# Expert weights loaded during the last slot unit; first tokens in two buffers, a low half on VectorE, query products reordered

### Which function is being tuned?

```python
# x: (16, 112, 256) f32, ctx: (16, 375, 256) f32
x = x + cross_attention(layernorm(x), ctx, ctx, mask)   # 16 heads
x = x + ffn_top2(layernorm(x))                          # 8 experts, top 2
# slot attention: 3 rounds, k and v from ctx
slots = layernorm(x)
kp, vp = rmsnorm(ctx) @ Wk.T, rmsnorm(ctx) @ Wv.T
for _ in range(3):
    q = rmsnorm(slots) @ Wq.T
    attn = softmax(einsum('bkd,bmd->bkm', q, kp) * 256 ** -0.5, axis=-2)
    attn = attn / (attn.sum(-1, keepdims=True) + 1e-6)
    slots = gru_cell(einsum('bkm,bmd->bkd', attn, vp), slots)
x = x + slots
# nearest centroid picks one of 8 experts for each token
y = layernorm(x)
xn = rmsnorm(y, scale)
ids = argmin(dist2(xn, centroids), axis=-1)
a, g = split(xn @ up_w[ids], 2)                         # up_w: (8, 256, 1024)
x = x + y + (a * silu(g)) @ down_w[ids]                 # down_w: (8, 512, 256)
```

### What does the change do?

The sizes of the slot stage's tensors are as before, but those that are not needed after its last unit stand together, and `up` is laid over them. SyncE loads four of its eight experts when the last unit's updates are turned, and the other four when the last gate is done, each ahead of a store of rows. The distances of two groups come before the last unit's transposes on TensorE, and their blocks are kept in spare columns of the weights. In the first unit the second pair of tokens goes to the buffer `un`, the second low half is made by VectorE, and the statistics of the last group come behind the first diagonals instead of ahead of them. All units run the query products in another order, and wait for the low halves only ahead of the two products that need them.

```diff
@@ -1371,7 +1371,8 @@
 
 
 ROUTING = {"scale": [P, D], "cT1": [P, DC, HP], "nx": [S, B], "ratio": [S, B], "dots": [S, NG - 1, GB, E1]}
-ROUTING_SIGNALS = ("s_in", "lnd", "nrm", "nxd", "t_up", "dt_up", "bk_up")
+ROUTING_SIGNALS = ("s_in", "lnd", "nrm", "nxd", "t_up", "dt_up", "bk_up", "u_in")
+EARLY = 4
 
 
 def phase_3(nc, ctx, a, t):
...
@@ -1404,34 +1405,42 @@
     ones = in_row[:, 0:P]
     mhalf = sb("mhalf3", [P, 1])
     rsq, row_ms = t["rsq"], sb("row_ms", [KP, GB * KT])
-    cx = [t["cx0"], sb("cx1", [KP, GB, KT, D + 1])]
-    cT = [t["cT0"], sb("cT1", [P, GB, DC, KEYS])]
     hT = [sb(f"hT{g}", [P, DC, GN]) for g in range(HB)]
-    hs = [[sb(f"h_{part}{g}", [P, DC, GN], F32R) for part in ("hi", "lo")] for g in range(2)]
-    us = [[sb(f"u_{part}{g}", [P, DC, GN], F32R) for part in ("hi", "lo")] for g in range(2)]
     kr = [sb(f"kr{g}", [KP, GB * KT]) for g in range(2)]
     st, mv, tmp = sb("st3", [S, GB, 6]), sb("mv3", [S, 2, GB, 2]), sb("tmp3", [S, 4, GB])
     both, share = sb("both3", [S, 2, GB, 2]), sb("share3", [S, GB])
-    diags = [sb(f"diag_{part}", [S, GN], F32R) for part in ("hi", "lo")]
     halves = [sb(f"root_{part}", [S, GB], F32R) for part in ("hi", "lo")]
     ones_r = sb("ones_r", [S, P], F32R)
     ms, rinv = sb("ms", [S, GB]), sb("rinv", [S, GB])
-    qT = hsq = sb("qT3", [P, DC, GN])
     nm, nb = sb("nm3", [KP, GB, KT]), sb("nb3", [KP, GB, KT])
-    e = sb("e3", [KP, GB, KT, S])
     es, er = sb("es3", [KP, GB, KT]), sb("er3", [KP, GB, KT])
-    uk, un = sb("uk", [S, 2, 2]), sb("un", [S, 2, D])
+    uk = sb("uk", [S, 2, 2])
     tr, tz = sb("tr", [P, DC, GN]), sb("tz", [P, DC, GN])
+
+    with ExitStack() as lent:
+
+        def sb(name, shape, dt=F32):
+            return lent.enter_context(nc.sbuf_tensor(name, shape, dt))
+
+        cx = [t["cx0"], sb("cx1", [KP, GB, KT, D + 1])]
+        cT = [t["cT0"], sb("cT1", [P, GB, DC, KEYS])]
+        e, un = sb("e3", [KP, GB, KT, S]), sb("un", [S, 2, D])
+        qT = hsq = sb("qT3", [P, DC, GN])
+        diags = [sb(f"diag_{part}", [S, GN], F32R) for part in ("hi", "lo")]
+        hs = [[sb(f"h_{part}{g}", [P, DC, GN], F32R) for part in ("hi", "lo")] for g in range(2)]
+        us = [[sb(f"u_{part}{g}", [P, DC, GN], F32R) for part in ("hi", "lo")] for g in range(2)]
+
+    up = t["up"] = t["routes"].enter_context(nc.sbuf_tensor("z_up", [P, E1, DC, 2 * F1], F32, side="right"))
 
     hh, nn = whh[:, :, 0:GN], wih[:, :, 0:GN]
     df = tr
     spread = wq[:].rearrange("p c d -> p (c d)")[:, 0:GN]
     sl = wv[:S]
-    spent = [part[:].rearrange("p i c m -> p (i c m)") for part in cT]
+    spent = cT[0][:].rearrange("p i c m -> p (i c m)")
     xn = [cx[0][:S, b // KT, b % KT, 0:D] for b in range(B - GB)]
-    xnT = [spent[0][:, g * DC * GN:(g + 1) * DC * GN].rearrange("p (c m) -> p c m", c=DC) for g in range(NG - 1)]
-    sq = spent[0][:S, (NG - 1) * DC * GN:(NG - 1) * DC * GN + D]
-    dT = [spent[1][:, g * S:(g + 1) * S] for g in range(NG - 1)]
+    xnT = [spent[:, g * DC * GN:(g + 1) * DC * GN].rearrange("p (c m) -> p c m", c=DC) for g in range(NG - 1)]
+    sq = spent[:S, (NG - 1) * DC * GN:(NG - 1) * DC * GN + D]
+    dT = [wih[:, 0, GN:GN + S], wih[:, 1, GN:GN + S], whh[:, 0, GN:GN + S]]
 
     pq, pg, pc, pu = (psum(n, [P, 2, 512]) for n in ("pq", "pg", "pc", "pu"))
 
@@ -1460,6 +1469,9 @@
     def last_unit(g):
         return g // 2 * 2 * ROUNDS + 2 * (ROUNDS - 1) + g % 2
 
+    def slot_rows(n, j):
+        return un if (n, j) == (0, 1) else sl
+
     def later(n):
 
         return n // (2 * ROUNDS) * 2 * (ROUNDS - 1) + n % (2 * ROUNDS) - 1
@@ -1484,8 +1496,8 @@
         return [(kind, c, k + off) for k in PERIODS for kind, c, off in order
                 if {"sl": is_first, "ss": is_later, "fin": is_last}.get(kind, is_unit)(k + off)]
 
-    AHEAD = (("tx", 0, 0), ("tx", 1, 0), ("tx", 0, 1), ("tx", 1, 1))
-    BEHIND = (("dt", 0, 0), ("dt", 0, 1), ("tx", 0, 2), ("tx", 1, 2), ("bk", 0, 0), ("bk", 0, 1), ("dt", 0, 2), ("bk", 0, 2))
+    AHEAD = (("tx", 0, 0), ("tx", 1, 0), ("tx", 0, 1), ("tx", 1, 1), ("dt", 0, 0), ("dt", 0, 1))
+    BEHIND = (("tx", 0, 2), ("tx", 1, 2), ("bk", 0, 0), ("bk", 0, 1), ("dt", 0, 2), ("bk", 0, 2))
     PQ = pieces(PQ_ORDER)
     PQ = {piece: i for i, piece in enumerate((*PQ[:-2], *AHEAD, *PQ[-2:], *BEHIND))}
     PG = {piece: i for i, piece in enumerate(pieces(PG_ORDER))}
@@ -1535,6 +1547,14 @@
             sp.wait_ge(u_pe, GB * (last_unit(g - 2) + 1))
             load(g)
         for g in range(NG):
+            if g == 2:
+                sp.wait_ge(x_pe, GB * UNITS)
+                for x in range(EARLY):
+                    sp.dma_start(up[:, x], a["up"][x].rearrange("(c p) n -> p c n", p=P)).then_inc(u_in, 16)
+            if g == 3:
+                sp.wait_ge(*pg_done("z", 1, UNITS - 1))
+                for x in range(EARLY, E1):
+                    sp.dma_start(up[:, x], a["up"][x].rearrange("(c p) n -> p c n", p=P)).then_inc(u_in, 16)
             sp.wait_ge(rt_up, LATE + 3 * (g + 1))
             sp.dma_start(t["x_rows"][g * GB * S:(g + 1) * GB * S, :].rearrange("(b s) d -> s b d", b=GB),
                          x_ext[:, g * GB:(g + 1) * GB, :]).then_inc(t["rows_out"], 16)
@@ -1553,11 +1573,11 @@
         def slots(n, j):
             if not is_first(n):
                 return
-            out = begin_q("sl", j, n)
+            out, rows = begin_q("sl", j, n), slot_rows(n, j)
             pe.wait_ge(sl_n, 2 * group(n) + j + 1)
             for c in range(DC):
                 for q in range(2):
-                    m = pe.transpose(out[:, (2 * c + q) * S:(2 * c + q + 1) * S], sl[:, q, c * P:(c + 1) * P], ident[:S, :S])
+                    m = pe.transpose(out[:, (2 * c + q) * S:(2 * c + q + 1) * S], rows[:, q, c * P:(c + 1) * P], ident[:S, :S])
             m.then_inc(pq_pe, 1)
 
         def sums(n):
@@ -1582,9 +1602,11 @@
             if not is_unit(n):
                 return
             out = begin_q("q", o, n)
-            pe.wait_ge(lo_up, DC * (n + 1))
-            terms = [(c, *xy) for c in range(DC) for xy in passes]
+            pe.wait_ge(hi_up, DC * (n + 1))
+            terms = [(c, x, y) for x, y in ((0, 0), (1, 0), (0, 1)) for c in range(DC)]
             for i, (c, x, y) in enumerate(terms):
+                if (c, y) == (0, 1):
+                    pe.wait_ge(lo_up, DC * (n + 1))
                 m = pe.matmul(out[:, 0:GN], wqk[x][:, c, o * P:(o + 1) * P], hs[n % 2][y][:, c, :],
                               start=(i == 0), stop=(i == len(terms) - 1))
             m.then_inc(pq_pe, 1)
@@ -1860,15 +1882,15 @@
         def slots(n, j):
             if not is_first(n):
                 return
-            g = group(n)
-            if 2 * g + j:
+            g, rows = group(n), slot_rows(n, j)
+            if g:
                 before = ("sl", 0, n) if j else ("sl", 1, [m for m in range(n) if is_first(m)][-1])
                 dve.wait_ge(*pq_done(*before))
             if g == NG - 1 and j == 0:
                 dve.wait_ge(rt_up, LATE)
             for q in range(2):
                 b = g * GB + 2 * j + q
-                m = dve.tensor_scalar(sl[:, q, :], x_all[:, b, :], mean[:, b:b + 1], roots[:, 0, b:b + 1], ALU.subtract, ALU.mult)
+                m = dve.tensor_scalar(rows[:, q, :], x_all[:, b, :], mean[:, b:b + 1], roots[:, 0, b:b + 1], ALU.subtract, ALU.mult)
             m.then_inc(sl_n, 1)
 
         def mean_squares(n):
@@ -2020,6 +2042,10 @@
                 dve.wait_ge(sq_up, DC * (later(n) - 1) + c + 1)
             dve.scalar_tensor_tensor(out=hT[group(n) % HB][:, c, :], in0=tz[:, c, :], scalar=0.5, in1=nn[:, c, :],
                                      op0=ALU.mult, op1=ALU.add).then_inc(h_up, 1)
+
+        def first_low():
+            dve.wait_ge(hi_up, 2)
+            dve.tensor_tensor(hs[0][1][:, 1, :], hT[0][:, 1, :], hs[0][0][:, 1, :].bitcast(F32), ALU.subtract).then_inc(lo_up, 1)
 
         def late_statistics():
             for i in range(GB):
@@ -2071,6 +2097,9 @@
             hidden_n(n - 1, 1)
             finish(n - 2, 0)
             diagonal(n)
+            if n == 0:
+                first_low()
+                late_statistics()
             finish(n - 2, 1)
             if n == UNITS:
                 dve.wait_ge(s_in, 32)
@@ -2137,8 +2166,6 @@
             update_hi(n, 2)
             update_hi(n, 3)
             update_lo(n, 2)
-            if n == -1:
-                late_statistics()
 
     @block.gpsimd
     def _(pool):
@@ -2153,7 +2180,7 @@
             pool.tensor_copy(cx[g % 2][:, :, :, D], row_rms[:, at].rearrange("p (i t) -> p i t", i=GB)).then_inc(km_up, 1)
 
         def low(n, c):
-            if not is_unit(n):
+            if not is_unit(n) or (n, c) == (0, 1):
                 return
             pool.wait_ge(hi_up, DC * n + c + 1)
             hi, lo = hs[n % 2]
...
@@ -2311,8 +2338,6 @@
 
     @block.sync
     def _(sp):
-        for e in range(E1):
```

(10 more changed lines are left out.)

### What does the profiler show before the change?

The page is one execution under the profiler, slowest core; times in us unless marked ns, Lnnn a source line. Parts: engine busy times, 40 slices in busy tenths (PEclk is TensorE's granted clock), DMA queues, the critical chain, the costliest instruction groups (busy, mean ns, idle before and its releaser), DMA issues. The chain is left out here.

```text
span 987.6 us, 23720 instructions
## 1 busy us (share of the span) xinstructions
PE 919.9 (93%) x7955; PEld 821.9 (83%) x7955; DVE 738.4 (75%) x2233; ACT 554.2 (56%) x1522; POOL 466.2 (47%) x641
## 2 busy tenths in 40 slices
PE   3999999999999998996999999999999997299997
PEld 3788888888888787995888989989899885299996
DVE  3789999999998675876577777887777776545553
ACT  1888888888888677663334443334433336154441
POOL 8676777677765576773122122222122213334542
PEclk9999999999999899997999999999999996599999
DMA  9301000100000021226300004400000002811110
GB/s 265 110 20 37 19 20 20 37 20 20 20 21 1 24 73 63 78 81 175 127 1 1 1 1 126 131 15 20 1 1 1 1 1 69 337 37 43 41 38 8
DMA packets 39545, 51.96 MB, mean 53 GB/s; under 512 B 6028, under 2 KB 35489, under 8 KB 39427
## 3 DMA queue, kind: packets, MB, share of 16 engines
q1 hardware_dynamic: 37410, 45.82, 14.9%
q0 software_dynamic: 2016, 4.64, 1.7%
HBM read 46.74 MB, written 4.62 MB: 52 GB/s over the span
## 5 line engine op out<-in xcount | busy, mean ns | idle before, releaser
L626 ACT ACTIVATE cx<-cT,nmax 112x375 f32<-112x375 f32 x256 | 153.3, 601 | 10.7 <-DVE nmax L822 8.1
L814 DVE CUSTOM_DVE_ANT_0 cT<-ps,maskf 112x375 f32<-112x375 f32 x256 | 128.0, 541 | 8.3 <-PE ps L341 7.6
L354 PE MATMUL pt<-ident,cx 112*125 112x112 f32 x768 | 122.6, 283 | 3.3 <-DVE eT L830 1.7
L354 PEld LDWEIGHTS pt<-ident,cx 112*125 112x125 f32 x768 | 100.6, 187 | 26.4 <-issue 17.6
L2180 POOL TENSOR_TENSOR tr<-hT,wihT 128x448 f32<-128x448 f32 x24 | 27.6, 1151 | 182.7 <-ACT wihT L1796 182.7
L1769 ACT ACTIVATE e<-pc,nb,kr 125x112 f32<-125x112 f32 x144 | 62.1, 442 | 52.7 <-DVE nb L1926 52.7
L2358 PEld LDWEIGHTS e_ph<-e_xT,e_wt 128*128 128x128 f32 x672 | 79.6, 195 | 3.2 <-ACT e_wt L2437 2.2
L2358 PE MATMUL e_ph<-e_xT,e_wt 128*128 128x128 f32 x672 | 80.0, 278 | 1.7 <-ACT e_wt L2437 1.1
L940 DVE SCALAR_TENSOR_TENSOR x_ext<-ps,gates,x_ext 112x256 f32<-112x256 f32 x128 | 52.8, 477 | 24.7 <-PE ps L516 24.5
L1603 PEld LDWEIGHTS pc<-qT,cT 128*125 128x125 f32 x576 | 68.2, 189 | 3.3 <-ACT e L1769 1.2
L1614 PE MATMUL pu<-cx,e 125*112 125x257 f32 x288 | 69.9, 382 | 0.3
(11 more groups left out here) (367 smaller groups left out, 2742.6 us busy)
## 6 DMA issues: line engine op xcount, KB each, us to landing
e_up<-in_up_dram SPq DMA_DIRECT2D x8, 1024.0 KB, 12.1
ctxT<-in_ctxT_dram SPq DMA_DIRECT2D x16, 375.0 KB, 3.0
cx<-in_ctx_dram SPq DMA_DIRECT2D x48, 125.0 KB
cT<-in_ctxT_dram SPq DMA_DIRECT2D x16, 375.0 KB
rows<-in_ctx_dram SPq DMA_DIRECT2D x12, 375.0 KB
down<-in_down_dram SPq DMA_DIRECT2D x8, 512.0 KB, 6.9
down<-in_w_dram SPq DMA_DIRECT2D x2, 1024.0 KB, 12.3
x_rows<-x_ext SPq DMA_DIRECT2D x4, 455.0 KB, 3.6
```

The lines of the kernel that those rows point to most:

```text
L354: m = pe.transpose(pt[:KP, j % 2, kt * S:(kt + 1) * S], ex[:, i % RING, kt * KP:(kt + 1) * KP], ident[:S, :S])
L626: act.activation(ex[:, i % RING, :], sm[:, i % RING, :], ACT.Exp, bias=nmax[par][:, i % H:i % H + 1], accum_out=esum[par][:, h:h + 1]).the ...
L814: dve.tensor_tensor_reduce(sm[:, i % RING, :], ps[:S, j, 0:KEYS], maskf[par][:], 1.0, -3.4028234e38, ALU.mult, ALU.max, mx[par][:, i % H:i ...
```

### What were the times without the change?

| what | value |
|---|---|
| median of 3 runs | 988.63 us (987.83 to 988.63) |
| the profiled execution, its span | 989.34 us, 987.6 us |
| PE, DVE, ACT, POOL busy | 93%, 75%, 56%, 47% |
| 449 to 455 us: PE busy, granted clock | 3.14 of 6 us, 0.50 |
| 455 to 462 us: PE busy, granted clock | 6.67 of 7 us, 0.73 |
| 820 to 835 us: PE busy, granted clock | 9.91 of 15 us, 0.63 |
| 845 to 853 us: PE busy, granted clock, DMA | 1.74 of 8 us, 0.50, 412 GB/s |
| 874 to 980 us: PE busy, granted clock | 105.26 of 106 us, 1.00 |
| idle time of ACT ahead of its first weight copy at 860.14, waiting for `up` | 16.15 us |

### Faster or slower?

The edit saved 0.81% of the run time.

The kernel after takes 980.60 us in the median (978.93 to 980.76) against 988.63 us (987.83 to 988.77) before: a ratio of 0.9919, 95% interval 0.9901 to 0.9937, or 8.0 us less. A fourth execution of it, at a mean granted clock of 0.748 where the others had 0.974 to 0.977, took 1158.23 us; 980.60 us is the median with it counted, and the median of the three others is 980.44 us. The profiled execution took 978.93 us, the shortest, against 989.34 us before; its span is 977.2 us against 987.6 us.

The account below looks back on a forecast made before the run. The prediction took the slot stage's steady part as bound by TensorE, so gains come only at its first unit, its end and the expert start: 3.1 + 2.7 + 2.8 = 8.6 us, 988.6 - 8.6 = 980.0 us, range 976.5 to 984.0.

Parts of the forecast that it names:

- First unit: Slot stage's first unit: first query product at 451.2 instead of 454.32, 3.1 us gained, nearly all of it kept.
- End of the slot stage: Slot stage's end: ScalarE's chain ends over 3 us earlier, GpSimd's end, perhaps 0.4 us later, sets the barrier; gain about 2.7 us.
- Expert start: Expert loop's start: with weights loaded during the last unit, the first gather takes 3.2 us instead of 6.0; gain 2.8 us.
- The way to the other side: Last unit: instructions or last rows' store stay behind one 10 us load half, giving 990 us; chance of slower 0.03.

### Why was the prediction right, and where one of its steps was not?

**The outcome.** The forecast was 980.0 us; 980.6 us were measured, 8.0 us less than before. The main cause is that three waits ahead of TensorE are shorter, all outside the steady units (those between the first scores and the end of the slot stage): the first scores of the slot stage come 3.4 us earlier, the barrier at its end 3.6 us earlier, and the first expert product 3.4 us earlier (26.00 us to 22.61 us after the third block's start). With the edits of the first unit put back the kernel took 983.5 us, with the old order of TensorE's products at the stage's end 983.4 us, and with the expert weights loaded in the third block again 985.9 us.

**First unit, 3.1 us forecast.** The step was that the products which need only high halves can start before the low halves are there, after tokens that no longer wait for a buffer. They started 3.90 us after the block's start instead of 7.37, and the scores 3.37 us earlier. With everything of the first unit put back the kernel took 983.49 us; with only the order of the products put back the scores came 1.2 us later, so the two buffers, the second low half on VectorE and the later statistics together give the other 2.2 us; they were not taken apart.

**End of the slot stage, 2.7 us forecast.** The step was that ScalarE's chain leaves the barrier, and that GpSimd's end, which then sets it, comes 0.4 us later through the longer TensorE order. The first half held; the second had the wrong sign. GpSimd's last instruction came 10.84 us after the first transposes of rows instead of 11.29 (827.86 - 817.02, 831.59 - 820.30): 0.45 us earlier. The distance products of two groups now run ahead of the last state's transposes; they fill the 1.66 us in which TensorE had waited for the last state, and the granted clock over 15 us from the first transposes of rows was 0.84 of the full 2.4 GHz instead of 0.63. The eight transposes of the last state ran at the full clock and took 1.06 us; before, right behind the wait of 1.66 us, they ran at half of it, 1.2 GHz, and took 1.93. With the products alone put back behind, they ran at half the clock and took 1.93 us again, the clock of the stretch was 0.63, the stretch was 15.69 us, and GpSimd's last instruction came 11.30 us after the first transposes. The term was 3.6 us instead of 2.7: the 0.4 us that did not come and the 0.45 us gained make up the difference.

The windows of the kernel after, of the one with the products put back, and of the kernel before (its eight transposes alone); in the first two the stretch stands first and the eight transposes second: busy time of PE, PEld, DVE, ACT and POOL, then granted clock, DMA share and GB/s.

```profile
817.00:832.00 15.00, 8.97 (x96) 6.50 (x94) 9.81 (x29) 9.67 (x31) 5.68 (x16) 0.84 0.85 314
821.25:822.31 1.06, 1.06 (x8) 0.81 (x8) 0.40 (x1) 0.94 (x4) 0.00 (x0) 1.00 1.02 417
```

```profile
816.30:832.00 15.70, 9.71 (x84) 6.68 (x82) 7.97 (x22) 7.47 (x22) 3.07 (x5) 0.63 0.80 300
820.56:822.49 1.93, 1.93 (x12) 1.59 (x16) 0.78 (x2) 0.00 (x0) 0.00 (x0) 0.50 1.03 420
```

```profile
824.52:826.45 1.93, 1.93 (x12) 1.59 (x16) 0.78 (x2) 0.00 (x0) 0.00 (x0) 0.50 0.00 0
```

**Expert start, 2.8 us forecast.** The step was that the first gather is slow because the weight load occupies the DMA engines. It went from 6.02 to 3.19 us, 2.83 us. The normalisation behind it, on VectorE, took 0.48 us instead of 1.05, 0.57 us more: 3.4 us in all. That last part is not the load's: the instruction took 0.48 us also with the loads put back into the third block. The rows at the end of this document show it meeting a GpSimd instruction; these 0.57 us may be luck. That traffic is the cause, and not the late weights, was shown with the weights loaded early and 8 MB copied elsewhere in their place: with packets of 4 KB, as the load has them, the gather took 7.2 us and the kernel 983.98 us; with the copy in 128 packets of 64 KB it took 12.3 us and the kernel 988.64 us. The Trainium skill, in "DMA: Bandwidth & Descriptors", section "Queues, rings and completion order", says that a DMA engine takes turns between its queues packet by packet. By that rule a gather waits longer behind larger packets, and these two runs agree in the direction. They do not show the mechanism: packets 16 times as large made the gather 9.1 us longer than in the kernel after, where the small ones made it 4.0 us longer.

**What the sum did not say.** It added the last two terms as if each stood alone. They do not: before, the weights were there 24.2 us after the third block's start, ahead of the first product at 26.0 us; with the loads alone put back, they were there at 27.8 us and became the limit. That kernel took 985.91 us, 5.3 us more than the kernel after, where the expert start had gained only 3.4 us between the traces before and after; TensorE idled 4.06 us until the first weight copy, instead of 0.61. Why the load came 3.6 us later is open: it was issued 1.0 us behind the store of the last rows instead of 4.2. From the first transposes of rows to the first expert product, the order of the distance products is worth 3.5 us with early weights and 0.7 us with late ones, in one trace each. The sum held because the change makes both edits.

**The way to the other side** was that bulk traffic beside the last unit, in two halves of about 10 us each, holds up instructions or the last store for 10 us. It did not happen, though the halves took 14.5 and 14.3 us from the first issue to the last landing (803.35 to 817.82 and 817.21 to 831.53): the weights lay ready 15 us ahead of their first use at 846.96, the stores of rows took 6.2 us to land in the median instead of 3.6, but the gathers waited for no store, and while the first half loaded (806 to 812 us, 414 GB/s) TensorE was busy all 6.00 us at the full clock.

**What the medians say beyond the traces.** The profiled executions differ by 10.4 us, the medians by 8.0 us. 0.6 us lie ahead of the second block, which is the same in both, and the profiled execution of the kernel after was the shortest of its kernel, 1.7 us under the median, while that of the kernel before, 989.34 us, lay 0.7 us above. What makes executions of one kernel differ is left open. In the traces the three gains come to 10.3 us (3.37 + 3.58 + 3.39) where 8.6 were forecast, each larger than its term; the steady units give 0.7 back. By the medians the gain is 8.0 us. So that 980.0 and 980.6 us lie so close is in part luck.

### What carries over to other kernels?

Where a stage begins with a small dependent load, look at what bulk transfer runs beside it: it can hold the small load up even when its own data is not yet needed, and more so in large packets. Before two gains on one chain are added, ask what the next wait behind each is; here one edit was worth 3.5 us with the other in place and 0.7 us without. Work that fills a wait of TensorE can pay twice, by itself and by the clock at which the next products run: 1.06 us instead of 1.93 for eight transposes.

### What did the runs show of the hardware?

The steady units took 0.7 us more in the profiled execution of the kernel after (361.26 us) than before (360.55 us). Their one edit, the new order of the query products, is not the cause: four more kernels that keep it took 360.41 to 360.80 us, and one with the old order 360.97 us. The difference sits in a VectorE instruction on 125x3 numbers that meets a GpSimd instruction on 128x448. Before, in the third unit, and after, at the same place:

```profile
498.51 1.18 POOL L2180 TENSOR_TENSOR tr<-hT,wihT 128x448 f32<-128x448 f32 x1 [9.43 <-ACT wihT L1796]
498.52 0.15 DVE L1938 TENSOR_TENSOR er<-er,kr 125x3 f32<-125x3 f32 x1
```

```profile
494.52 1.15 POOL L2207 TENSOR_TENSOR tr<-hT,wihT 128x448 f32<-128x448 f32 x1 [9.43 <-ACT wihT L1818]
494.54 1.15 DVE L1960 TENSOR_TENSOR er<-er,kr 125x3 f32<-125x3 f32 x1
```

Starting 0.02 us behind GpSimd instead of 0.01, the VectorE instruction lasts 1.15 us, until GpSimd is through, instead of 0.15; a unit gets about 0.2 us longer. The two meet 11 times in each of eight traces. Those VectorE instructions that started up to 0.013 us behind GpSimd all took 0.15 or 0.16 us, and those that started 0.017 us or more behind all took over 1.1 us. In the steady units it happened 6 times before and 9 times after. In six further kernels, which differ from the one after only outside these units or in the order of the query products, it happened 5, 5, 5, 6, 6 and 8 times, and the same stretch took 360.41, 360.49, 360.71, 360.77, 360.80 and 360.97 us. So it goes by small shifts in time and not by one edit. Whether it also makes executions of one kernel differ is not shown, each kernel having one trace. The Trainium skill, in "SBUF — State Buffer", section "SBUF: two separate sides", describes a port pair that VectorE, in an instruction with two SBUF inputs, and GpSimd take from each other for a whole instruction; the two rows of the kernel after agree with it. That VectorE was not held up in the kernel before, though its row starts 0.01 us behind GpSimd's there too, is left open by the rows.

The normalisation of the first expert tile meets a GpSimd instruction in the same way. Before, and with the loads alone put back into the third block:

```profile
859.50 1.05 DVE L2553 SCALAR_TENSOR_TENSOR e_xs<-e_xm,e_xt,z_scale 128x256 f32<-128x256 f32 x1
859.55 0.72 POOL L2632 TENSOR_TENSOR e_res<-e_xt,e_xm 128x256 f32<-128x256 f32 x1 [1.49 <-DVE e_xm L2548]
```

```profile
852.43 0.48 DVE L2572 SCALAR_TENSOR_TENSOR e_xs<-e_xm,e_xt,z_scale 128x256 f32<-128x256 f32 x1
852.49 1.01 POOL L2651 TENSOR_TENSOR e_res<-e_xt,e_xm 128x256 f32<-128x256 f32 x1 [1.50 <-DVE e_xm L2567]
```

VectorE's row starts about 0.05 us ahead in both; before it took the longer of its two times, and with the loads put back GpSimd's did. In the kernel after the two do not meet.

An 8 MB copy whose data nobody needs took back 3.4 us of the gain with packets of 4 KB, and all 8 us with packets of 64 KB. The second was not expected.
